# AdaLN block, two layers: weights of the first expert passes turned on TensorE, output bias on GpSimd, second batch later, parts straight from PSUM

## The edit

- In layer 2's projection VectorE's first pass over each q, k and s tile (bias, temperature) goes. ACT makes the first part, and VectorE the remainder, straight from PSUM. GpSimd multiplies Wq and its bias by the temperature once, early on.
- The output bias is no longer a matmul of one row in front of the output product. GpSimd adds it to x after the layer's first norm.
- For passes 0 to 3 the chosen weights are turned by a TensorE transpose, copied to rows by VectorE (`keep_weights`), and written to DRAM in rows of 512 bytes; later passes write them as before.
- The second batch's residuals, statistics, norm, turns and logits stand later in the four programs.

```diff
             for x in range(X1):
-                sp.wait_ge(s["g_cw"], x + 1)
-                for e in range(E1):
-                    sp.dma_start(CWD[x % 2, e, :].rearrange("(t p) -> p t", p=P), GW[:, GT * (x % G):GT * (x % G) + GT, e],
-                                 allow_slow_non_contiguous=True).then_inc(s["g_cw_out"], 16)
+                if x < G:
+                    sp.wait_ge(s["g_cwt_copied"], x + 1)
+                    for t in range(GT):
+                        sp.dma_start(CWD[x % 2, :, P * t:P * t + P], CWT[E1 * t:E1 * t + E1, :]).then_inc(s["g_cw_out"], 16)
+                else:
+                    sp.wait_ge(s["g_cw"], x + 1)
+                    for e in range(E1):
+                        sp.dma_start(CWD[x % 2, e, :].rearrange("(t p) -> p t", p=P), GW[:, GT * (x % G):GT * (x % G) + GT, e],
+                                     allow_slow_non_contiguous=True).then_inc(s["g_cw_out"], 16)
...
             def out_product(g):
                 pe.wait_ge(s["norm_done1"], 2 if g == 1 else g + 1)
                 b, bank = g // 2, out_bank[g]
-                mm(PS[:, bank, :], ONES[0:1, :], BOG[0:1, b, :].unsqueeze(1).broadcast_to([1, GT, P]), start=True, stop=False)
                 for t in range(GT):
                     at = 512 * g + P * t
-                    last = mm(PS[:, bank, P * t:P * t + P], hT[:, at:at + P], WOG[:, 1, b, :], start=False, stop=t == GT - 1)
+                    last = mm(PS[:, bank, P * t:P * t + P], hT[:, at:at + P], WOG[:, 1, b, :], start=True, stop=True)
                 last.then_inc(s["o_psum1"], 1)
...
-                if x >= 2:
-
+                if G - 1 <= x <= G:
+
+                    pe.wait_ge(s["g_cwt_copied"], 2 * x - G)
+                elif x > G:
                     pe.wait_ge(s["g_tanh_in"], x)
...
+            def turn_weights(x):
+
+                pe.wait_ge(s["g_cw"], x + 1)
+                tr(PS[0:E1 * GT, logits_bank(x), P:2 * P], CWC[:, :, :].rearrange("p t e -> p (t e)"), IDF).then_inc(s["g_cwt"], 1)
...
 
             up(0, 0)
+            turn_weights(0)
             logits(1)
             for x in range(X1):
                 up(x, 1)
+                down(x, 0)
                 if x == 1:
                     turn_tokens(2)
-                down(x, 0)
+                if 2 < x < X1 - 2:
+                    logits(x + 2)
+                up(x, 2)
                 if x == 1:
                     turn_tokens(3)
-                if 2 <= x < X1 - 2:
-                    logits(x + 2)
-                up(x, 2)
+                if x == 2:
+                    turn_weights(3)
+                down(x, 1)
+                if x == 2:
+                    logits(4)
                 if x == 0:
+                    turn_weights(1)
                     spread(2)
                     spread(3)
                 if x == 1:
                     logits(2)
-                down(x, 1)
                 if x > X1 - G:
                     finish(x - 1 - X1 + G)
                 up(x, 3)
+                down(x, 2)
                 if x == 0:
                     out_product(2)
-                down(x, 2)
-                if x == 0:
-                    out_product(3)
                 if x == 1:
+                    turn_weights(2)
                     logits(3)
                 if x + 1 < X1:
                     up(x + 1, 0)
+                if x == 0:
+                    out_product(3)
                 down(x, 3)
             finish(G - 1)
...
                 def high(i):
-                    act.wait_ge(s[f"tile_ready{l}"], i + 1)
-                    A(part(l, i, 0), temp(l, i, TA), ACT.Copy).then_inc(s[f"high_ready{l}"], 1)
+                    if l == 0:
+                        act.wait_ge(s["tile_ready0"], i + 1)
+                        A(part(l, i, 0), temp(l, i, TA), ACT.Copy).then_inc(s["high_ready0"], 1)
+                        return
+                    g, x = tiles[1][i]
+                    bank = 2 + place[1][g, x] % 6
+                    act.wait_ge(s["proj_psum1"], place[1][g, x] + 1)
+                    if x == "s":
+                        A(part(l, i, 0), PS[0:H, bank, :], ACT.Copy, scale=TEMP[0:H, 0:1]).then_inc(s["high_ready1"], 1)
+                    else:
+                        bias = BCOL[:, 2:3] if x == "q" else BCOL[:, 0:1]
+                        A(part(l, i, 0), PS[:, bank, :], ACT.Identity, bias=bias).then_inc(s["high_ready1"], 1)
...
+            gelu(0, 0, range(2))
             tanh(0)
-            gelu(0, 0)
+            gelu(0, 0, range(2, FC))
             for x in range(X1):
                 gelu(x, 1)
                 if x == 0:
                     tanh(1)
                 if x == 1:
+                    normalised(2)
+                    normalised(3)
                     keep_tokens(2)
                 if x == 2:
                     tanh(3)
                 gelu(x, 2)
                 if x == 1:
                     keep_tokens(3)
-                if 2 <= x < X1 - 2:
+                if 2 < x < X1 - 2:
                     tanh(x + 2)
                 gelu(x, 3)
-                if x == 1:
-                    tanh(2)
+                if x in (1, 2):
+                    tanh(2 * x)
                 if x + 1 < X1:
                     gelu(x + 1, 0)
-                if x == 0:
-                    normalised(2)
-                    normalised(3)
...
-                        elif x == "k":
-                            ins = V.tensor_scalar(dst, src, BCOL[:, 0:1], None, ALU.add)
-                        else:
-                            ins = V.tensor_scalar(dst, PS[0:H, 2 + k % 6, :], TEMP[0:H, 0:1], None, ALU.mult)
-                        ins.then_inc(s["proj_read1"], 1)
-                        dve.wait_ge(s["proj_read1"], freed[1][g, x][1])
-                        dve.sem_inc(s["tile_ready1"], 1)
+                    tok = slice(512 * (g % 2), 512 * (g % 2) + 512)
+                    V.tensor_tensor(dst, src, COS[:, tok], ALU.mult).then_inc(s["proj_read0"], 1)
+                    dve.wait_ge(s["proj_psum0"], k + 2)
...
-                    V.tensor_tensor(temp(l, i, TR), temp(l, i, TA), part(l, i, 0), ALU.subtract).then_inc(s[f"rest_ready{l}"], 1)
+                    if l == 0:
+                        V.tensor_tensor(temp(l, i, TR), temp(l, i, TA), part(l, i, 0), ALU.subtract).then_inc(s["rest_ready0"], 1)
+                    else:
+                        g, x = tiles[1][i]
+                        bank = 2 + place[1][g, x] % 6
+                        if x == "s":
+                            V.scalar_tensor_tensor(temp(l, i, TR), PS[0:H, bank, :], TEMP[0:H, 0:1], part(l, i, 0), ALU.mult, ALU.subtract)\
+                                .then_inc(s["rest_ready1"], 1)
+                        else:
+                            bias = BCOL[:, 2:3] if x == "q" else BCOL[:, 0:1]
+                            V.scalar_tensor_tensor(temp(l, i, TR), PS[:, bank, :], bias, part(l, i, 0), ALU.add, ALU.subtract)\
+                                .then_inc(s["rest_ready1"], 1)
+                        dve.wait_ge(s["rest_ready1"], i + 1)
+                        dve.sem_inc(s["proj_read1"], 1)
...
+                    elif x in ("q", "k", "s") and l == 0:
                         tile(i)
                         if i:
                             rest(i - 1)
                         i += 1
-                rest(i - 1)
+                    elif x in ("q", "k", "s"):
+                        rest(i)
+                        i += 1
+                if l == 0:
+                    rest(i - 1)
...
+                V.tensor_tensor(CWC[:, :, :] if x < G else lw, th, SELE[:, :, :], ALU.mult).then_inc(s["g_cw"], 1)
+
+            def keep_weights(x):
+                dve.wait_ge(s["g_cwt"], x + 1)
+                if x:
+                    dve.wait_ge(s["g_cw_out"], 16 * GT * x)
+                V.tensor_copy(CWT, PS[0:E1 * GT, logits_bank(x), P:2 * P]).then_inc(s["g_cwt_copied"], 1)
...
+            chosen(0)
             low(0, 0, 0)
             low(0, 0, 1)
-            chosen(0)
+            keep_weights(0)
             low(0, 0, 2)
             low(0, 0, 3)
             for x in range(X1):
-                more, choose = x + 1 < X1, 2 <= x < X1 - 2
...
@@ -1765,43 +1806,53 @@
                     middle(x + 2)
                 low(x, 2, 3)
                 if x == 0:
+                    keep_weights(1)
                     divided(1, 2)
                     divided(1, 3)
-                if x == 1:
-                    compare(2)
-                    rank(2)
+                if x == 2:
+                    keep_weights(3)
                 if choose:
                     distances(x + 2)
                 low(x, 3, 0)
                 if x == 1:
+                    compare(2)
+                    rank(2)
+                low(x, 3, 1)
+                weigh(x, 1)
+                if x == 1:
                     middle(2)
                     distances(2)
-                low(x, 3, 1)
-                weigh(x, 1)
```

(92 more changed lines are left out.)

## The program it belongs to

```python
def _L1_attn_ref(x, Wq, bq, ..., Wo, bo, Wqs, bqs, Wks, bks, Wvs, bvs, temp):
    q = split(x @ Wq.T + bq); k = split(x @ Wk.T + bk); v = split(x @ Wv.T + bv)
    q_stp = q @ Wqs.T + bqs
    cross_kv = jnp.cross(k @ Wks.T + bks, v @ Wvs.T + bvs, axis=-1)
    scores = (einsum('bhqd,bhkd->bhqk', q, k) + einsum('bhqc,bhkc->bhqk', q_stp, cross_kv)) * temp
    out = einsum('bhqk,bhkd->bhqd', softmax(scores), v)
    return out @ Wo.T + bo

def _more_forward(x, Wg, bg, W1, b1, W2, b2):          # R = 4 rounds, E = 4, TOPK = 2
    for r in range(R):
        logits = flat @ Wg[r] + bg[r]
        vals, idx = top_k(logits, TOPK); w = softmax(vals)
        cw = sum(one_hot(idx, E) * w[..., None], axis=1)
        hmid = gelu(einsum('nh,ehf->enf', flat, W1) + b1)
        y = einsum('enf,efh->enh', hmid, W2) + b2
        cur = cur + einsum('ne,enh->nh', cw, y)

h = layernorm(x) * (1 + ca) + sa
x = x + ga * _L1_attn_ref(h, ...)
h = layernorm(x) * (1 + cb) + sb
x = x + gb * _more_forward(h, ...)
```

## Baseline

| what | value |
|---|---|
| time, median of 3 runs | 1436.38 us (1436.35 to 1448.14) |
| profiled execution | 1444.61 us, span 1442.3 us |
| mean granted TensorE clock | 0.939 of full speed |
| busy: PE, DVE, ACT, POOL | 1159.6 (80%), 1128.6 (78%), 860.1 (60%), 259.7 us (18%) |
| chain that ended last, by engine | PE 53%, DVE 27%, issue 9%, ACT 6%, DMA 2%, POOL 1% |
| VectorE maxima in the attentions (L1338), each | 685 ns |
| TensorE products of an expert pass (L849 to L851), each | 397 to 415 ns |
| operand copies KT and QT, issue to landing, median | 2.0 us |

### One profiled run, no edit

How to read it: one execution, slowest core, us unless ns; L and a number is a source line. 1 busy time by engine, 2 the same in 40 slices (tenths; PEclk the granted TensorE clock), 3 DMA queues, 4 the chain that set the end, 5 groups by cost and what they waited for, 6 DMA issues and landing times.

```text
span 1442.3 us, 20432 instructions
## 1 busy us (share of the span) xinstructions
PE 1159.6 (80%) x6778; PEld 608.7 (42%) x6778; DVE 1128.6 (78%) x2358; ACT 860.1 (60%) x1315; POOL 259.7 (18%) x330
## 2 busy tenths in 40 slices
PE   1838888888589896836777777778878999999998
PEld 1502222222368662401111111112457787877786
DVE  7677778773889859598988888886667777777776
ACT  3316666666422222515777777777756787787876
POOL 8130000000000200210000000031023242333323
PEclk9959999999689989857999999999998999999999
DMA  6011111100000000010110101000111221212120
GB/s 194 1 42 30 35 32 36 36 18 8 1 1 0 1 0 0 5 33 19 24 26 20 28 18 30 19 14 6 31 31 30 60 59 30 57 33 59 30 67 22
DMA packets 69410, 42.85 MB, mean 30 GB/s; under 512 B 49432, under 2 KB 58460, under 8 KB 67132
## 3 DMA queue, kind: packets, MB, share of 16 engines
q1 hardware_dynamic: 69308, 41.56, 11.8%
HBM read 23.76 MB, written 1.18 MB: 17 GB/s over the span
## 4 chain that ended last, share of the span: by engine, by line
PE 53%; DVE 27%; issue 9%; ACT 6%; DMA 2%; POOL 1%; SPq 1%; DVEq 0%; ACTq 0%; POOLq 0%
PE PS L577 15%; PE PS L543 11%; DVE NMA L1338 9%; PE PS L719 4%; PE PS L849 4%; PE PS L851 4%; PE PS L850 4%; PE PS L558 3%; ACT HMH L1189 2%; DVE HML L1704 2%; ACT XH L1186 2%; DVE X L1493 2%; PE PS L711 1%; DVE PROD L1449 1%; DVE CMP L1679 1%
## 5 line engine op out<-in xcount | busy, mean ns | idle before, releaser
L996 ACT ACTIVATE PB<-PS 128x1024 f32<-128x1024 f32 (+1 forms) x448 | 415.6, 932 | 184.1 <-PE PS L558 116.5
L543 PE MATMUL PS<-KT,QT 64*128 64x512 bf16 (+3 forms) x896 | 175.3, 382 | 167.9 <-DVE NMA L1338 115.5
L1338 DVE TENSOR_REDUCE NMA<-PS 128x1 f32<-128x512 f32 x384 | 247.3, 685 | 57.0 <-PE PS L543 54.2
L1704 DVE TENSOR_TENSOR HML<-XH,HMH 128x512 fp32r<-128x512 f32 x256 | 198.2, 787 | 81.2 <-ACT HMH L1189 76.5
L577 PE MATMUL PS<-PB,VA 128*32 128x512 f32 (+3 forms) x1792 | 252.7, 562 | 0.2 <-ACT OT L1010 0.2
L543 PEld LDWEIGHTS PS<-KT,QT 64*128 64x128 bf16 x896 | 50.5, 93 | 420.9 <-DVE NMA L1338 198.9
L1186 ACT ACTIVATE XH<-PS,B 128x512 f32<-128x512 f32 x256 | 182.5, 713 | 53.8 <-PE PS L851 50.4
L1189 ACT ACTIVATE HMH<-PS,B 128x512 fp32r<-128x512 f32 x256 | 183.8, 718 | 0.0
L1338 DVE TENSOR_REDUCE NMB<-PS 128x1 f32<-128x512 f32 x256 | 164.9, 685 | 10.7 <-PE PS L543 10.6
L558 PE MATMUL PS<-QT,KT 64*128 64x512 bf16 (+3 forms) x896 | 164.4, 358 | 2.7 <-ACT PB L996 2.4
L1933 POOL TENSOR_TENSOR hT<-hT,HX 128x512 f32<-128x512 f32 x64 | 95.5, 1492 | 286.1 <-DVE HX L1713 286.0
(11 more groups left out here) (258 smaller groups left out, 1587.1 us busy)
## 6 DMA issues: line engine op xcount, KB each, us to landing
PB<-chosen SPq DMA_DIRECT2D x16, 1024.0 KB, 4.9
KT<-KP SPq DMA_DIRECT2D x192, 32.0 KB, 2.0
QT<-QP SPq DMA_DIRECT2D x192, 32.0 KB, 2.0
hT<-OT SPq DMA_DIRECT2D x64, 32.0 KB
X<-in_L_attn_x SPq DMA_DIRECT2D x2, 512.0 KB, 4.9
CSV<-in_rope SPq DMA_DIRECT2D x1, 1024.0 KB, 4.8
W<-in_L_ffn_W SPq DMA_DIRECT2D x1, 1024.0 KB, 6.2
W<-in_L_ffn_W SPq DMA_DIRECT2D x4, 256.0 KB, 6.8
```

Of the source, the lines that this page charges most:

```text
L543: mm(PS[:, banks[a], 0:w], QT[64 * a:64 * a + 64, r, P * i:P * i + P], KT[64 * a:64 * a + 64, r, 512 * c:512 * c + w], start=True, stop=Tr ...
L996: A(PB[:, 2 * (j % 2) + half, :, q0:512], PS[:, 2 * (n % 2):2 * (n % 2) + 2, q0:512], ACT.Exp, scale=scale)\
L1338: V.tensor_reduce(dst[:, v % 2, a, i:i + 1], PS[:, bank, 0:w], AX.X, ALU.max).then_inc(s[f"mx_reduced{l}"], 1)
L1704: V.tensor_tensor(HML[:, at, :], HMF[:, f, :], HMH[:, at, :].bitcast(F32), ALU.subtract).then_inc(s["g_lo"], 1)
```

## Measured

Run time went down by 0.59%.

The changed kernel takes 1431.97 us, against 1439.91 us before (medians of ten runs each; the three runs given above are among the ten). The ratio is 0.9941, 95% interval 0.992 to 0.9962: about 8 us less. Forecast were 18 us less, 1418 us in a range of 1407 to 1429.

What follows compares the result with a forecast made beforehand. The prediction held that chains, not one engine's load, set the time in each of three places. Its terms, 6.5 + 1.5 + 7 + 3, summed to 18 us less: 1418 us, range 1407 to 1429.

Steps and rivals of the forecast that it cites:

- the chosen weights: First expert pass: scattered write of 10.60 us falls to 3 with issues; weights arrive some 7 us earlier.
- the second batch's later steps: First expert passes: the later second batch closes part of TensorE's 4.53 us hole at 1100, gaining 3 us.
- Layer 2's projection: Start of second layer's attention: sixth tile about 6 us earlier, VectorE clear before the operands land; 6 to 7 us gained.
- What sets the new pace: Layer 2's projection: ACT sets the pace, at two 0.63 us passes per tile plus the value and a copies.
- The gain reaching the end: Second layer's attention: VectorE's maxima run at a fixed rate, so the 6 to 7 us shift reaches the end.
- The bias products: End of attention: four go, two on the chain at 1.05 us each; GpSimd adds off the path; 1 to 2 us.
- turning and copying: First expert pass: estimated at 1 us, beside 3 us for the write with its issues.
- strongest way to the other side: Expert passes: in-order TensorE waits; four holes of about 6 us with lowered clock give 1440 us; slower overall 0.05.

## Afterwards

### Why the prediction was right in its front and wrong in its expert stage

**The main cause.** The change made the kernel about 8 us faster (1439.91 to 1431.97 us, ratio 0.9941), and nearly all of that is its front: the parts straight from PSUM and the bias without matmuls. With these two alone and the expert stage put back the ratio is 0.9935 (1433.25 us, 6.4 us less by the medians). The rewritten expert stage, for which 10 of the 18 us were forecast (7 for the chosen weights, 3 for the second batch's later steps), nets close to nothing: from the first logits to the first weighing (the first product of an expert's result with its chosen weights) of the fourth pass of 512 tokens it took 115.39 and 116.89 us. The old order took 119.64 and 114.82 us in two traces of the kernel before, and 112.09 and 120.69 us in two with the new front. Its gain is real at the first weighing, and is given back because TensorE, which runs its program in order, now stands in front of the transposes of the chosen weights and of logits that share their bank: 5.83 us before the third pass, 2.76 and 2.30 us in the third pass, 2.00 us in the first. Behind the longer ones comes a spell at the lower clock (granted 0.66 and 0.51 in the stretches read).

With the third pass's transpose moved behind products that were ready, the kernel took 1427.36 us and this stage 110.84 us; with one more call of logits moved, 1422.57 us and 109.01 us. So the order of the calls, and not the work they hold, cost the expert stage its gain. That holds for these two calls; the waits at the other two transposes, 2.00 and 2.76 us, were left in place.

**Layer 2's projection: 6 to 7 us forecast, 7.1 us measured.** What held the tiles was read rightly: ACT waited 10.4 us for VectorE up to the sixth tile (GpSimd's last step on it), and with VectorE's first pass gone that tile was done 6.0 us sooner. The unchanged 10.9 us of operand copies followed. The rest, 0.9 us, is that VectorE, before, was still busy with the projection when the first product came. What sets the new pace was read wrongly. The prediction had ACT set it, with two passes of 0.63 us per tile; ACT now waits 6.6 us for TensorE's projection products, and the chain of waits runs through these. So the 6 us, for which no sum was given, came out right by a limit that the prediction did not name, and in that they are partly luck.

**The gain reaching the end: right.** From the first maximum on, the attention ran at its old rate (399.07 us before, 397.10 after, the difference being the bias), so the shift went through.

**The bias products: 1 to 2 us forecast, 2.0 us measured.** TensorE was busy without a break there, so each 1.05 us taken away counted in full, and GpSimd's additions cost nothing that showed. The prediction counted two of the four bias products as on the chain. The chain of the trace before has the other two as well, in the first expert passes:

```profile
1054.07 2.07 PE PS L629 x2
1061.95 1.05 PE PS L629 x2
```

With the new front and the old expert order the three passes behind the first weighing took 86.79 and 87.95 us, against 89.88 and 89.42 us before, so these two are probably worth 1.5 to 3 us more. In the whole change the new waits hide this.

**The chosen weights: 7 us forecast, and this is the step that failed.** That the write, 10.60 us long, would fall to about 3 us with its issues was right: from the first issue to that of the spread (the copy of the weights to all partitions) it took 2.2 us, against 12.2 us before. And the weighing did come sooner after the logits, by 5 to 9.5 us against the kernel before. What failed was taking that for a gain at the end. The new path puts three engines' programs in a row, ACT's, VectorE's and TensorE's, with TensorE's transpose at the end, and its input is made late in the other two, for the third pass behind a whole expert's GELUs and a tanh. The sum priced turning and copying at 1 us, the time of the work; the price was the waiting: 10.6 us at the transposes and 2.3 us at the logits behind them. The prediction named this as its strongest way to the other side, but as a case apart, with four holes of 6 us, and left it out of the sum. With the expert stage at about zero, as measured, the sum would have been the front's 9.1 us (7.1 + 2.0); the measured interval of the ratio is 5.5 to 11.5 us.

On the order of TensorE's work the Trainium skill says, in "PSUM — Partial Sum Buffer", section "Engine vs sequencer instructions", that matmuls start and complete in program order. The trace agrees: the first products of the third pass stood behind a transpose of 0.38 us that waited 5.83 us, and moving them ahead of it took 4.6 us off the kernel.

**The second batch's steps later: 3 us forecast.** The forecast was that moving the second batch's residuals, statistics and logits back would close part of a hole in the third pass. TensorE's wait of 4.5 us there did go. In its place stand the waits at the fourth pass's transpose and at the logits behind its copy, 2.76 us and 2.30 us (2.77 and 1.00 in the second trace), so little or nothing was left of it.

**What varies from run to run.** The old order holds a copy of 1 MB on its path, the spread, whose length varied from 4.67 to 12.16 us over four traces. The new order took that off the path: its first weighing came 20.26 to 20.47 us after the first logits in all four traces that have it, against 25.30 to 32.74 us. So a single pair of traces could show anything from 5 us lost to 5 us gained in the expert stage.

### What to carry to other kernels

When a transfer is shortened by a detour over another in-order engine, price the detour by what stands behind it in that engine's program while its input is late, not by the work it adds. Put the detour behind work that is ready: here one moved line gave 4.6 us. And before a stage's gain is added to a sum, ask in the same rows which engine will be the next to wait, and for whom.

### What the runs showed of the hardware

- Four writes of single 4-byte elements (2 KB each) took 10.36 to 10.60 us in the chain in four traces, and the next copy was issued 11.9 to 12.2 us after the first of them. As rows of 512 bytes the same data let the next copy be issued 2.2 us after the first write. In "DMA: Bandwidth & Descriptors", section "Specifications", the Trainium skill puts the least transfer for full rate at 512 bytes or more. No run here measures a rate or a size in between.
- The spread copy of 1 MB behind these writes, with the next pass's 4-byte writes queued right behind it, took 4.67, 4.81, 8.95 and 12.16 us in the chain, twice in the kernel before (8.95, 4.81) and twice with the new front alone (4.67, 12.16). What makes it long was not tried.
- VectorE's subtraction of two SBUF operands took 0.69 us for 128 x 512 with GpSimd idle and 1.55 to 1.65 us with GpSimd at work on the parts, here both in the projection of the kernel before, with GpSimd's row:

```profile
593.03 0.69 DVE L1301 TENSOR_TENSOR PB<-PB,QP 128x512 f32<-128x512 f32 x1
594.46 1.16 POOL L1872 TENSOR_TENSOR QP<-PB,QP 128x512 bf16<-128x512 f32 x1 [46.96 <-ACT QP L963]
594.52 1.65 DVE L1301 TENSOR_TENSOR PB<-PB,KP 128x512 f32<-128x512 f32 x1
```

With its first operand in PSUM and one scalar more it took 0.74 to 0.75 us throughout, with GpSimd at work too. So the remainder straight from PSUM saved twice here: a pass, and the longer time of the next.
- The same wait of 2.87 us did not always cost the same clock. Ahead of one sum of 32 products in layer 1 TensorE waited 2.86 or 2.87 us in all eight traces. In six the granted clock stayed at 1.00 and the sum took 7.17 us; in two it was 0.60 and 0.62 from 480 to 485 us, and the sum took 10.11 us. So one trace of a spell like this is no price for it.
